# Attention and expert kernel: projections into the units' banks, a ring of four, 128-row gates, and another order of the attention step

## The edit

The W projection of unit n goes into that unit's own bank in all steps but the last; the wo folding becomes a fill of the ring; the freed bank 4 makes it a ring of four. The probabilities of units 2 and 3 get buffers of their own (in `x_sb`), as do the maxima and sums, so that all four units' scores can be worked on at once; the orders of all four engines are new. The gate matmul contracts over 128 rows in place of 17; the rows beyond 17 of its weights are zeros. In the part before the loop, some banks are exchanged.

```diff
-PE_STEP = [("S", 0), ("Q", 0), ("Q", 1), ("V", 0), ("T", 0), ("Q", 2), ("G", 0), ("T", 1),
-           ("Q", 3), ("O", 0), ("O", 1), ("S", 1), ("V", 1), ("P", 0), ("X", 0), ("Q", 4),
-           ("X", 1), ("G", 1), ("Q", 5), ("W", 0), ("T", 2), ("V", 2), ("W", 1), ("T", 3),
-           ("Q", 6), ("O", 2), ("O", 3), ("G", 2), ("Q", 7), ("X", 2), ("X", 3), ("V", 3),
+PE_STEP = [("Q", 0), ("Q", 1), ("S", 0), ("S", 1), ("V", 0), ("Q", 2), ("V", 1), ("Q", 3),
+           ("T", 0), ("T", 1), ("G", 0), ("P", 0), ("Q", 4), ("O", 0), ("O", 1), ("G", 1),
+           ("Q", 5), ("T", 2), ("X", 0), ("X", 1), ("G", 2), ("V", 2), ("W", 0), ("W", 1),
+           ("T", 3), ("O", 2), ("Q", 6), ("O", 3), ("X", 2), ("Q", 7), ("X", 3), ("V", 3),
            ("W", 2), ("W", 3)]
-ACT_STEP = [("E", 0), ("E", 1), ("V", 0), ("T", 0), ("T", 1), ("GH", 0), ("O", 0), ("O", 1),
-            ("V", 1), ("E", 2), ("X", 0), ("X", 1), ("E", 3), ("PH", 0), ("GH", 1), ("T", 2),
-            ("V", 2), ("T", 3), ("O", 2), ("O", 3), ("GH", 2), ("X", 2), ("X", 3), ("V", 3),
+ACT_STEP = [("E", 0), ("E", 1), ("V", 0), ("V", 1), ("T", 0), ("T", 1), ("E", 2), ("GH", 0),
+            ("O", 0), ("O", 1), ("E", 3), ("T", 2), ("X", 0), ("X", 1), ("PH", 0), ("GH", 1),
+            ("GH", 2), ("V", 2), ("T", 3), ("O", 2), ("O", 3), ("X", 2), ("X", 3), ("V", 3),
             ("GR", 0)]
-DVE_STEP = [("M", 0), ("M", 1), ("QA", 0), ("QA", 1), ("QA", 2), ("G", 0), ("N", 0), ("N", 1),
-            ("QA", 3), ("M", 2), ("M", 3), ("P", 0), ("QA", 4), ("XL", 0), ("XL", 1), ("G", 1),
-            ("QA", 5), ("W", 0), ("N", 2), ("W", 1), ("N", 3), ("QA", 6), ("G", 2), ("QA", 7),
-            ("XL", 2), ("XL", 3), ("W", 2), ("W", 3)]
+DVE_STEP = [("QA", 0), ("QA", 1), ("M", 0), ("M", 1), ("M", 2), ("M", 3), ("QA", 2), ("QA", 3),
+            ("G", 0), ("P", 0), ("N", 0), ("N", 1), ("QA", 4), ("G", 1), ("QA", 5), ("XL", 0),
+            ("XL", 1), ("G", 2), ("N", 2), ("W", 0), ("W", 1), ("N", 3), ("QA", 6), ("XL", 2),
+            ("QA", 7), ("XL", 3), ("W", 2), ("W", 3)]
...
-FILL_KINDS = "QVG"
+FILL_KINDS = "QVGP"
...
-            ("Q", 6), ("Q", 7), ("V", 3), ("G1", 0), ("G1", 1), ("G1", 2)])
-RING = 3
+            ("Q", 6), ("Q", 7), ("V", 3), ("P", 0), ("G1", 0), ("G1", 1), ("G1", 2)])
+RING = 4
...
-        gate_t = w_hi[0:GK, :, 1, 0:512]
+        gate_rows = w_hi[:, :, 1, 0:512]
+        gate_t = gate_rows[0:GK]
...
+        probs_late = x_sb[:, 0:4, :].rearrange("p (s b) d -> p s (b d)", s=2)
+        def probs_of(n):
+            return probs[:, n] if n < 2 else probs_late[:, n - 2]
...
-        W_BANK = bank[4]
-        RING_BANK = bank[5:8]
+        RING_BANK = bank[5], bank[6], bank[7], bank[4]
         def w_bank(n, last):
-            return bank[4 + n % 2] if last else W_BANK
+            return bank[4 + n % 2] if last else UNIT_BANK[n]
...
-            act.sem_inc(p_turned, 2)
+            act.sem_inc(p_turned, 4)
...
                     if kind == "S":
                         if not at:
                             pe.wait_ge(rotated, p * 8 + (8 + 4 * n))
+                            pe.wait_ge(w_added, p * 4 - 1 + 2 * n)
...
                     if kind == "O":
                         if n == 0:
-                            if at:
-                                pe.wait_ge(rotated, p * 8 + 12)
                             pe.wait_ge(v_moved[slot], half * 32 + 32)
...
                         pe.wait_ge(ol_kept, p * 4 + (2 * group + 6))
-                        pe.wait_ge(w_added, unit + 1 if at else unit)
-                        if n == 3 and at:
-                            pe.wait_ge(rotated, p * 8 + 16)
-                        if n == 0 and at:
-                            pe.wait_ge(wo_folded, p + 2)
+                        if not at:
+                            pe.wait_ge(w_added, unit)
...
                     if kind == "Q":
                         if n == 0:
                             pe.wait_ge(w_lo_done, p * 3 + 6)
+                        if n == 1:
+                            pe.wait_ge(rotated, p * 8 + 12)
+                            pe.wait_ge(w_added, p * 4 + 1)
                         project(of, 1 - slot, n)
...
             def gate(slot, half):
-                return pe.matmul(bank[6 + slot][:, :], w_hi[0:GK, slot, 0, 512:UPW],
-                                 gate_t[:, half], start=True, stop=True)
+                return pe.matmul(bank[6 + slot][:, :], w_hi[:, slot, 0, 512:UPW],
+                                 gate_rows[:, half], start=True, stop=True)
```

More of the change, by code:

```diff
@@ L25 @@
 RMS_EPS = 1e-6
-PE_STEP = [("S", 0), ("Q", 0), ("Q", 1), ("V", 0), ("T", 0), ("Q", 2), ("G", 0), ("T", 1),
[3 rows of a table removed]
+PE_STEP = [("Q", 0), ("Q", 1), ("S", 0), ("S", 1), ("V", 0), ("Q", 2), ("V", 1), ("Q", 3),
[3 rows of a table added]
            ("W", 2), ("W", 3)]
-ACT_STEP = [("E", 0), ("E", 1), ("V", 0), ("T", 0), ("T", 1), ("GH", 0), ("O", 0), ("O", 1),
-            ("V", 1), ("E", 2), ("X", 0), ("X", 1), ("E", 3), ("PH", 0), ("GH", 1), ("T", 2),
-            ("V", 2), ("T", 3), ("O", 2), ("O", 3), ("GH", 2), ("X", 2), ("X", 3), ("V", 3),
+ACT_STEP = [("E", 0), ("E", 1), ("V", 0), ("V", 1), ("T", 0), ("T", 1), ("E", 2), ("GH", 0),
+            ("O", 0), ("O", 1), ("E", 3), ("T", 2), ("X", 0), ("X", 1), ("PH", 0), ("GH", 1),
+            ("GH", 2), ("V", 2), ("T", 3), ("O", 2), ("O", 3), ("X", 2), ("X", 3), ("V", 3),
             ("GR", 0)]
-DVE_STEP = [("M", 0), ("M", 1), ("QA", 0), ("QA", 1), ("QA", 2), ("G", 0), ("N", 0), ("N", 1),
[3 rows of a table removed]
-POOL_STEP = [("QB", 1), ("GL", 0), ("QB", 3), ("PG", 0), ("PL", 0), ("GL", 1), ("QB", 5),
+DVE_STEP = [("QA", 0), ("QA", 1), ("M", 0), ("M", 1), ("M", 2), ("M", 3), ("QA", 2), ("QA", 3),
[3 rows of a table added]
+POOL_STEP = [("QB", 1), ("QB", 3), ("GL", 0), ("PG", 0), ("PL", 0), ("QB", 5), ("GL", 1),
              ("GL", 2), ("QB", 7), ("GT", 0)]
@@ L115, in build @@
         o_lo = sb("o_lo", [128, 2, 512], f32r)
-        neg_max = sb("neg_max", [128, 2, 4])
-        row_sum = sb("row_sum", [128, 2, 4])
-        row_inv = sb("row_inv", [128, 2, 4])
+        neg_max = sb("neg_max", [128, 4, 4])
+        row_sum = sb("row_sum", [128, 4, 4])
+        row_inv = sb("row_inv", [128, 4, 4])
         mod_b = sb("mod_b", [128, 2, D])
@@ L162, in build @@
         UNIT_BANK = bank[0:4]
-        W_BANK = bank[4]
-        RING_BANK = bank[5:8]
+        RING_BANK = bank[5], bank[6], bank[7], bank[4]
         def w_bank(n, last):
-            return bank[4 + n % 2] if last else W_BANK
+            return bank[4 + n % 2] if last else UNIT_BANK[n]
         FILL_BANK = bank[6:8]
         LG_BANK = bank[0]
-        H_BANK = bank[2], bank[3], bank[0], bank[4]
+        H_BANK = bank[4], bank[2], bank[0], bank[3]
         (ld_x, ld_tab, ld_mod_a, ld_mod_b, ld_mod_c, ld_small, ld_lora, ld_lora_all, ld_c, ld_id,
@@ L203, in build @@
         filled = sem("filled")
-        fill_kept = [sem("fill_kept0"), sem("fill_kept1"), sem("fill_kept2")]
+        fill_kept = [sem("fill_kept0"), sem("fill_kept1"), sem("fill_kept2"),
+                     sem("fill_kept3")]
         rotated = sem("rotated")
@@ L208, in build @@
         w_hi_done, w_lo_done = sem("w_hi_done"), sem("w_lo_done")
-        wo_lora, wo_folded = sem("wo_lora"), sem("wo_folded")
         wo_gated, wo_hi_done, wo_lo_done = sem("wo_gated"), sem("wo_hi_done"), sem("wo_lo_done")
@@ L259, in lo_of_weights, with gate_wo @@
             eng.wait_ge(w_lo_done, count)
-        def gate_wo(eng, count, slot):
-            eng.wait_ge(wo_folded, count)
+        def gate_wo(eng, of, count, slot):
+            eng.wait_ge(of[1], of[3])
             eng.tensor_tensor(out=wo_raw[:, slot], in0=wo_raw[:, slot],
@@ L450, in step @@
                     if kind == "PG":
-                        gate_wo(pool, p + 2, 1 - slot)
+                        gate_wo(pool, fill(p, at["P", 0]), p + 2, 1 - slot)
                     if kind == "PL":
@@ L619, in step @@
                         for b in range(4):
[L620 to L623, removed]
+                            at_b = probs_of(n)[:, b * 128:b * 128 + 128]
+                            last = act.activation(at_b, at_b, ACT.Exp, bias=neg_max[:, n, b:b + 1],
+                                                  accum_out=row_sum[:, n, b:b + 1])
                         last.then_inc(exped, 1)
                     if kind == "T":
-                        act.wait_ge(p_turned, unit + 3)
+                        act.wait_ge(p_turned, unit + 5)
                         act.activation(probs_t[:, n % 2], UNIT_BANK[n][:, :], ACT.Copy) \
@@ L635, in step @@
                                                   result[:, b * 128:b * 128 + 128], ACT.Identity,
-                                                  scale=row_inv[:, n % 2, b:b + 1])
+                                                  scale=row_inv[:, n, b:b + 1])
                         last.then_inc(o_kept, 1)
@@ L763, in fold, with fold_wo @@
```

(47 more changed lines are left out.)

## The program it belongs to

```python
h = layernorm(x) * (1 + ca) + sa                       # sa, ca, ga, sb, cb, gb from silu(c) @ wmod
hn = h * rsqrt(mean(h * h) + 1e-6) * norm_w
Q, K, V = (hn @ W.T + hn @ A.T @ B.T / 16 for each)    # 16 heads of 128, LoRA of rank 16
Q, K = rope(Q), rope(K)
attn = softmax(Q @ K.T / sqrt(128) + mask)             # each token sees itself and the 63 before it
out = attn @ V                                         # then @ wo.T, with a LoRA of its own
x = x + ga * (h + lora_proj(out, wo, oA, oB))
h2 = layernorm(x) * (1 + cb) + sb
gates = top-2 of softmax(h2 @ gate_w.T) over 8 experts, normalised
y = sum_e gates[e] * (silu(h2 @ w1[e]) * (h2 @ w3[e])) @ w2[e] + shared expert of the same form
x = x + gb * y                                         # 176 columns an expert, 352 shared
```

## The kernel as it stood

| what | value |
|---|---|
| time, median of 3 runs | 515.48 us (514.93 to 515.6) |
| the profiled execution: time, span | 515.61 us, 513.8 us |
| TensorE matmuls (PE) | 457.6 us busy, 89% of the span |
| VectorE, ScalarE, GpSimd | 292.8, 255.6, 229.3 us busy |
| TensorE on the chain that ended last | 77% |
| exponentials (L620), x128 | 49.6 us, 390 ns each |
| one group's scores (L1182) on the chain | 1.90 to 1.91 us |
| gate matmul (L1275), x25 in the trace | 497 ns each |

### Profiler output for the unedited kernel

How to read it: one execution, slowest core, us unless ns; L and a number is a source line. 1 busy time by engine, 2 the same in 40 slices (tenths; PEclk the granted TensorE clock), 3 DMA queues, 4 the chain that set the end, 5 groups by cost and what they waited for, 6 DMA issues and landing times.

```text
span 513.8 us, 10335 instructions
## 1 busy us (share of the span) xinstructions
PE 457.6 (89%) x3807; PEld 388.5 (76%) x3809; DVE 292.8 (57%) x520; ACT 255.6 (50%) x696; POOL 229.3 (45%) x176
## 2 busy tenths in 40 slices
PE   1869599999999999999999999776899999999995
PEld 0658488788788788888888888665787787787784
DVE  2995956476575566565665665535474444554444
ACT  3630546466566466565465464364555454444441
POOL 2315895444445454454454443101234554554531
PEclk9978899999999999999999999997779999999999
DMA  8910500510510500600600300700023333243311
GB/s 254 316 31 1 163 29 1 121 72 1 139 50 0 151 38 0 174 15 0 188 1 0 78 1 2 221 2 26 1 72 87 93 107 87 92 108 86 93 51 41
DMA packets 17160, 38.45 MB, mean 75 GB/s; under 512 B 2352, under 2 KB 8624, under 8 KB 16624
## 3 DMA queue, kind: packets, MB, share of 16 engines
q1 hardware_dynamic: 16880, 37.73, 25.5%
q10 hardware_dynamic: 256, 0.39, 0.3%
HBM read 29.21 MB, written 1.05 MB: 59 GB/s over the span
## 4 chain that ended last, share of the span: by engine, by line
PE 77%; DVE 13%; ACT 4%; issue 3%; DMA 2%; DVEq 0%; SPq 0%; POOL 0%; ACTq 0%; POOLq 0%
PE bank L1050 50%; PE bank L1290 8%; PE bank L1206 5%; PE bank L1182 5%; DVE o_lo L908 3%; PE bank L1193 3%; PE bank L1275 2%; DMA lora_raw<-in_lora_pairs 2%; ACT probs L620 1%; DVE w_lo L256 1%; DVE res L915 1%; DVE rot_b L781 1%; PE bank L1218 1%; PE bank L1068 1%; DVE rot_a L781 1%
## 5 line engine op out<-in xcount | busy, mean ns | idle before, releaser
L1050 PE MATMUL bank<-hi_t,w_hi 128*128 128x512 f32 x240 | 101.9, 424 | 10.4 <-DVE w_lo L256 5.7
L1050 PE MATMUL bank<-lo_t,w_hi 128*128 128x512 f32 x240 | 97.7, 407 | 0.0
L1050 PE MATMUL bank<-hi_t,w_lo 128*128 128x512 f32 x240 | 97.4, 406 | 0.0
L462 POOL TENSOR_TENSOR w_lo<-w_raw,w_hi 128x640 fp32r<-128x640 f32 x28 | 44.2, 1579 | 82.8 <-ACT w_hi L599 82.6
L620 ACT ACTIVATE probs<-probs,neg_max 128x128 f32<-128x128 f32 x128 | 49.6, 390 | 46.7 <-DVE neg_max L899 46.7
L1050 PEld LDWEIGHTS bank<-hi_t,w_hi 128*128 128x128 f32 x240 | 47.4, 198 | 20.2 <-issue 10.6
L1050 PEld LDWEIGHTS bank<-hi_t,w_lo 128*128 128x128 f32 x240 | 47.3, 197 | 10.9
L1050 PE MATMUL bank<-wo_hi,o_hi 128*128 128x256 f32 x128 | 39.1, 306 | 16.3 <-DVE o_lo L908 7.2
L1050 PEld LDWEIGHTS bank<-lo_t,w_hi 128*128 128x128 f32 x240 | 47.6, 198 | 7.2
L915 DVE TENSOR_TENSOR res<-bank,res 128x512 f32<-128x512 f32 x32 | 22.1, 692 | 49.0 <-PE bank L1050 48.8
L399 POOL TENSOR_TENSOR q_t<-rot_a 128x512 f32<-128x512 f32 x16 | 20.7, 1292 | 58.8 <-DVE rot_a L783 57.8
(11 more groups left out here) (152 smaller groups left out, 1226.5 us busy)
## 6 DMA issues: line engine op xcount, KB each, us to landing
w_raw<-in_w_up SPq DMA_DIRECT2D x28, 320.0 KB, 3.0
w_raw<-in_w_qkv SPq DMA_DIRECT2D x8, 768.0 KB, 6.2
v_off<-v_sb SPq DMA_DIRECT2D x8, 512.0 KB, 5.9
v_off<-v_sb SPq DMA_DIRECT2D x8, 448.0 KB, 4.0
wo_raw<-in_w_down SPq DMA_DIRECT2D x28, 128.0 KB, 2.0
lora_raw<-in_lora_pairs SPq DMA_DIRECT2D x9, 384.0 KB, 4.9
wo_raw<-in_w_o SPq DMA_DIRECT2D x8, 256.0 KB, 6.0
x_sb<-in_x SPq DMA_DIRECT2D x1, 1024.0 KB, 7.8
```

What stands on the lines that cost most here:

```text
L462: pool.tensor_tensor(out=w_lo[:, s % 2, 0, 0:UPW], in0=raw_up(s), in1=w_hi[:, s % 2, 0, 0:UPW].bitcast(f32), op=ALU.subtract) \
L1050: last = pe.matmul(dst, lhs(a, at), rhs(b, at), start=n == 1, stop=n == 3 * len(contraction), **more)
```

## On the chip

Faster: a run takes 4.0% less time than it did.

The changed kernel takes 493.97 us (median of 4 runs, 493.23 to 498.78), the kernel before 515.54 us (4 runs, 514.93 to 515.83): a ratio of 0.960, with a 95% interval of 0.954 to 0.966.

The account below looks back on a forecast made before the run. TensorE was taken to bound both changed parts, the attention and feed-forward loops. From 515.5 us, 7.5 for gates and 3.5 for attention steps came off and 1.5 at the start was added: 506.0 us, between 501.5 and 512.0.

Parts of the forecast that it names:

- The gates: Gate matmuls: the 128-row form loses the 0.29 us gap at each of some 26 gates, 7.5 us less.
- The attention step: Attention loop: the 1.0 us wait goes, new waits leave 1.2 of 1.8 us idle; six steps give 3.5 us.
- The start: First attention step: scores no longer fill part of the 5.7 us wait for the low weights, 1.5 us lost.
- The part behind the loop: After the attention loop: little changes in the last step; no gain or loss was entered before the gates.
- The strongest way to the other side: Gates and attention: gate gap stays, ScalarE delays W0 and W2, steps idle 2.3 us: 520.0 us; slower, chance 0.07.

## Afterwards

### Why the prediction was wrong

The direction was right, but the sum came to 9.5 us less and 21.6 were measured. The main causes of the measured outcome are two: the W projections (those with wo) in banks of their own with the ring's fourth bank (alone: 503.7 us beside 514.5, 10.9 us less), and the gate matmul over 128 rows (alone: 505.3 us beside 513.7, and 8.9 us less between the first gate and the end). Both together, with the old orders, have a ratio of 0.961 to the kernel before, the full change 0.960.

Of the 12 us that the forecast missed, the start accounts for 4.3 (1.5 us lost were forecast, 2.8 won were measured), the part between the loop and the first gate for 4.0 (nothing was forecast), the attention loop for 2.5 and the gates for 1.4.

**The gates: right mechanism, size short by 1.4 us.** The forecast put the gap around a 17-row gate at 0.29 us, times 26: 7.5 us. Measured 8.9 us, with 25 gates. The step that missed took two of three gaps: it compared the start of the matmul ahead with the start of the one behind. In the trace of the kernel before the loss goes on one matmul further (start us, duration us):

```profile
400.52 0.39 PE L1050 MATMUL bank<-hi_t,w_lo 128*128 128x512 f32 x1
400.84 0.50 PE L1275 MATMUL bank<-w_hi 17*128 17x512 f32 x1
401.27 0.39 PE L1290 MATMUL bank<-wo_hi,o_hi 128*128 128x256 f32 x1
401.50 0.28 PE L1290 MATMUL bank<-wo_lo,o_hi 128*128 128x256 f32 x1
401.62 0.28 PE L1290 MATMUL bank<-wo_hi,o_lo 128*128 128x256 f32 x1
```

The starts are 0.32, 0.43, 0.23 and 0.12 us apart, where 0.23, 0.23, 0.12 and 0.12 are plain. That is 0.09 + 0.20 + 0.11 = 0.40 us a gate, and the gates moved from 4.81 to 4.41 us apart. The Trainium skill, TensorEngine Tiling (Array Packing), Key Properties, says that a change of the tiling mode drains TensorE. These rows agree: here the change to 17 rows and back costs a gap on the way in and two behind.

**The attention step: right mechanism, short by 2.5 us.** The forecast took away the wait for the added output, 1.0 us, let the new order cost a part of that, so that a step keeps 1.2 of 1.8 us of idle time, and so won 0.6 us a step and 3.5 us over the loop. Measured: a step went from 37.87 us (the forecast had read 35 to 37 off the number of waits) to 36.77 us, 1.1 us less, and the loop from step 1 on takes 6.0 us less. The wait for the added output did go. By the profile's own count of waits a step idled 1.9 us before and 0.9 in the change, so 1.2 was 0.3 us too much. The rest lies in what this count leaves out, since it begins only when no matmul is still under way. The kernel before around the W projections of units 0, 2 and 3, then the change around those of units 0 and 2 (start us, duration us, in brackets the wait):

```profile
156.49 0.40 PE L1050 MATMUL bank<-hi_t,w_lo 128*128 128x512 f32 x1
157.58 0.38 PE L1050 MATMUL bank<-wo_hi,o_hi 128*128 128x256 f32 x1 [0.69 <-DVE o_lo L908]
...
170.14 0.28 PE L1050 MATMUL bank<-w_hi,lo_t 128*128 128x256 f32 x1
170.69 0.39 PE L1050 MATMUL bank<-wo_hi,o_hi 128*128 128x256 f32 x1 [0.27 <-DVE o_lo L908]
...
172.10 0.28 PE L1050 MATMUL bank<-wo_hi,o_lo 128*128 128x256 f32 x1
173.35 0.38 PE L1050 MATMUL bank<-wo_hi,o_hi 128*128 128x256 f32 x1 [0.97 <-DVE res L915]
```

```profile
155.11 0.28 PE L1057 MATMUL bank<-w_hi,lo_t 128*128 128x256 f32 x1
155.91 0.36 PE L1057 MATMUL bank<-wo_hi,o_hi 128*128 128x256 f32 x1 [0.53 <-DVE o_lo L915]
...
166.66 0.28 PE L1057 MATMUL bank<-w_hi,lo_t 128*128 128x256 f32 x1
167.34 0.39 PE L1057 MATMUL bank<-wo_hi,o_hi 128*128 128x256 f32 x1 [0.40 <-DVE o_lo L915]
```

By the distances of starts, less the plain distance of 0.12 or 0.23 us, the old step lost 0.86, 0.43 and 1.13 us, 2.4 us, against 0.68 and 0.56, 1.2 us, in the change. The forecast charged the new order some 0.3 us a step. On the new banks it costs 0.1 us (36.77 against 36.67), on the old ones 1.1 us (38.9 us a step, 523.0 us in all).

**The start: the named cost is real, and the sign was wrong, because what outweighs it was missed.** The forecast said 1.5 us lost, because the first scores no longer run while TensorE waits for the low weights. That wait did grow, from 5.7 to 7.6 us, and the first scores now lengthen step 0, the first step of the attention. The first term that was missed lies ahead of step 0, where the banks win at least 1.3 us: with three ring banks this part took 48.8 to 50.3 us in four traces, with four 47.2 to 47.5 in four. Up to 1.5 us more differ between traces of the same code. The clock does not decide it: 47.24 us came with 8.3, 17.0 and 19.5 us at 1.2 GHz. A wait of TensorE that had not been read stands there, the third line among those of the kernel before, 0:80:

```profile
PE bank L1050 <- DVE w_lo L256: 5.7, 1, 5.7
PE bank L1125 <- DVE q_t L813: 5.0, 2, 2.5
PE bank L1050 <- DVE rot_b L783: 1.9, 1, 1.9
```

It is a projection that waits until VectorE has read a bank of the ring. With three banks it is 1.2 to 1.9 us, with four 0 to 0.9, and this part takes 47.24 us with 0, 0.4 or 0.9 us of it alike, so this wait alone does not set the length. VectorE, which makes the low weights after these projections, waits for them 3.6 us in three traces with three banks and 5.3 in the kernel before, and 2.5 to 2.7 us in all four with four banks. That fits the ring; no run changed the ring alone.

In step 0 three terms cancel: 38.56 us before and after. The banks take 1.2 us off it, as off every step. The scores that moved into it cost about 2.1 us: with equal banks it is 38.87 us in the new order and 36.36 in the old, and 0.4 of these 2.5 us are clock. And the clock was at 1.2 GHz for 5.6 us of it before and for 3.7 after; half of such time is lost, as two traces of the same code show (37.28 us with 5.4 us of it, 36.36 with 3.5), so this gave 0.9 us that the change did not earn.

**The part behind the loop: not foreseen, and not earned.** The forecast said that little changes in the last step and had nothing for the rest; the change took 49.84 us for what had taken 54.63. TensorE runs the same work in the same order in both. The difference is the time at 1.2 GHz: 23.9 us before, 13.7 after. With only the gates put back on 17 rows, which TensorE reaches later, the same part took 55.64 us with 23.8 us at 1.2 GHz. So the shorter form is one that the changed kernel met in its profiled run, and its four runs, 493.2 to 498.8 us with mean clocks of 0.978 down to 0.950, spread over about as much. That the clock decides this much of the part was shown from the other side: 13 useless matmuls in TensorE's waits took the kernel before from 513.7 to 508.9 us and the part from 54.6 to 49.1 us.

**The orders.** With banks and 17-row gates the old orders take 503.7 us, the new ones 507.9 us on the same chip: 4.2 us more, of which 2.5 fall into step 0, 0.9 into the loop and 0.9 into the part behind it. The last 0.9 are not shown to be the orders': with banks, 128-row gates and the old orders that part took 55.75 us in the profiled run, as long as with the new ones. So the orders cost about 3 us, 2.1 in step 0 and 0.9 in the loop. By the traces the 21.7 us of the table are then gates 8.9, banks 9.5 (1.3 ahead of step 0, 1.2 in it, 7.0 in the loop), orders -3.0, clock 4.9 (0.9 in step 0, 4.8 behind the loop, less the 0.8 ahead of the first gate), and 1.5 ahead of step 0 by which traces of the same code differ. What decides which course the clock takes stays open: only the profiled runs show it, one for each kernel.

The strongest way to the other side was a gap that belonged to the gate's operands, and a ScalarE that held up the W projections until a step idled 2.3 us. Neither came: the gap went with the rows alone, and the waits ahead of the W projections summed to 1.2 us a step by the distances of starts, near what was foreseen.

### What to carry to other kernels

When a matmul with few rows stands among full ones, look at the distance of starts over the next two or three matmuls, not only at its own duration; padding its rows with zeros cost nothing here and gave 0.40 us each time. Where an engine waits for a buffer, give it another buffer before reordering: the banks alone gave 10.9 us, the orders without the banks lost 9.3 (523.0 for 513.7). Measure what a step loses by the distances of starts, and read the waits of the part ahead of the loop too; a forecast across a part with a changing clock should be as wide as the clock's share, here about 5 us of 494.

### What the runs showed of the hardware

- Not every height below 128 costs a switch. The 96-row matmuls of the LoRA folding follow a full one at the plain distance, in the kernel before (start us, duration us):

```profile
152.36 0.28 PE L1050 MATMUL bank<-w_lo,hi_t 128*128 128x256 f32 x1
152.48 0.28 PE L1050 MATMUL bank<-w_hi,lo_t 128*128 128x256 f32 x1
...
152.60 0.40 PE L1077 MATMUL bank<-lora_c,lora_p 96*128 96x256 f32 x2
```

  They start 0.12 us apart, while the 17-row gate lost 0.09 us at its start and 0.31 us behind it.
- TensorE's clock fell to 1.2 GHz in a part in which its waits were 1.4 to 2.9 us long between bursts of work; the loop from step 1 on, with waits up to 1.0 us, held 2.4 GHz throughout in every trace. In eight traces the part behind the loop spent 23.8 to 23.9 us at 1.2 GHz in six, 13.7 in the change and 6.8 with the waits filled, and took 54.6 to 55.8, 49.8 and 49.1 us.
- Matmuls whose results nobody reads made a kernel 4.7 us faster (508.94 for 513.68 us) by keeping that clock up. The Trainium skill, TensorE: Matmul & The Clock Gate, HAM oscillation, describes how waits between bursts halve TensorE's clock; the granted clock of 0.78 against 0.93 in this part agrees.
